# A fused ViT block on 8 cores: TensorE order, load times, GpSimd pacing and token groups of the first two stages changed

## The chip, the cores and the metric
One Trainium2 chip. The same program runs on its 8 cores at once, each with its own two images to finish. The metric is the device time in microseconds of the slowest core. Engines are named as the profile names them: PE (TensorE), ACT (ScalarE), DVE (VectorE), POOL (GpSimd), SP (SyncE, which issues every DMA here).

## What is computed
Sixteen images of 224 x 224 are cut into 784 patches of 8 x 8 each. The reference, cut to what matters:

```python
h = einsum(patches, W) + b                                   # 64 features a token
h = h + retrieved(layernorm(h))                              # test-time memory
h = h + ffn(layernorm(h))                                    # attention + top-2 of 8 experts
# retrieved: keys, queries, values = x@Wk, x@Wq, x@Wv ; alr = sigmoid(x@Wlr + blr) * 0.1
# loss = sum over ALL tokens of alr * mean((lmm(keys) - values)**2), lmm = two residual silu layers
# one AdamW step on the two layers' weights with the loss's gradient, then lmm(queries)
```

The gradient runs over the tokens of all sixteen images. Every core computes it in full, so that no core waits for another; only then does each core carry on with its own two images.

## The kernel before
The 12,544 tokens lie feature-major on 128 partitions: one half of them on partitions 0 to 63, the other half on 64 to 127, 6,272 columns (HALF) in all. The columns are worked through in 13 groups: `GROUP_W` is twelve times 512 and once 128, `GROUP_AT` the column at which each begins. Groups 3 and 4 hold the core's own images (`OWN_GROUP`).

**First stage** (page line by line, g = 0 to 12). PE multiplies the patches by the centred patch weights (`centred`, L756), ACT squares (`squares`), PE averages the squares over the features (`variances`, L750), ACT takes the logarithm and exp(-0.5 x) of it (`deviations`: tiles logv and rs), DVE multiplies (`normalised`, L1626) and writes x1f. PE then turns x1f to token rows (`turn_tokens`, L791), and DVE copies these to x_rows (`token_rows`, L1634). Column 0 of the rows is the learning rate's logit; ACT and DVE make a rate of it in three batches of groups (`BATCHES` = 0 to 3, 4 to 6, 7 to 9; `learning_odds`, `learning_rates`), groups 10 to 12 get theirs by a tanh later. POOL multiplies the rows by the rates (L615), as soon as a batch has its rates.

Each engine runs its own list in a written order. PE's list for group g is `centred(g + 1)`, `turn_tokens(g - 2)`, `variances(g)`; PE works strictly in that order. `centred` has four banks, `variances` a single one, so that `variances(g)` waits for the logarithm of group g - 1. `turn_tokens(g)` waits for `normalised(g)` and for `token_rows(g - 1)`. ACT's list is `squares(g + 1)`, `deviations(g)`. DVE's is `token_rows(g - 2)`, `normalised(g)`. Two things are put in once: the tokens of the own images (`own_tokens`, L782, and h_own, L1661, at g = 2 and 3), and at g = `FOLD_GROUP` the folded weights (`folded_weights` on PE; `scaled_weights` on DVE, L1605 to L1607, then `folded_copies` and `centring` in the next two groups).

**Second stage** (the gradient, again g = 0 to 12). For each group PE computes the error's pre-activations (`pair_error`, the w_kmv rows of L756), turns silu and both gradients to rows (L791 again), hands the gradient back (`handed_back`) and adds the weight gradients of group g - 2 (`gradient`, L807 and L809, in two halves). ACT computes silu, tanh and silu less 1 of both layers. DVE has eight passes over the group: silu_rows (s_rows, L1713), dsum (L1683), dz1f (L1691), slope2 (u, L1725), error (L1728, which raises `kmv_used`), dz2f (L1733), slope1 of the next group (u, L1698), and from g = 3 on a `low_part` of the experts' weights (L1650). `pair_error(g)` waits for `kmv_used` of group g - 1. `gradient` waits for the rows that POOL has multiplied (`x_weighted`).

**SP's list**: the patches in eight parts (`LOAD_FROM`; group 0, 1 and 2 alone, then two groups at a time), each but the first ones paced by `hc_ps`; seven small loads; the experts' first-layer weights mraw (four parts of two DMAs, L565), part k > 0 paced by `dz2_ready` k; and six later loads (rope twice, con twice, w2, wo, L568), paced by `dz2_ready` 4 to 9, so one in each group of the second stage.

After the second stage come the summed gradients (gsum, L1751), the updated weights, the two own images' recall, attention and experts; the change touches nothing of these.

Of the kernel before, what the change touches and what calls it, by code (L numbers as in the profile page):

```python
# [54 lines left out]
HALF = IMAGES * TOK // 2  # L55
WIDE = 512
RECALL_PIECES = [(0, 2), (2, 4), (4, 6), (6, 7)]
GROUP_W = [WIDE] * (HALF // WIDE) + [HALF % WIDE]
GROUPS = len(GROUP_W)
GROUP_AT = [sum(GROUP_W[:g]) for g in range(GROUPS)]  # L60
CHUNK = 128
# [47 lines left out]
BATCHES = [(0, 4), (4, 7), (7, 10)]  # L109
# [57 lines left out]
def vit_block(nc, A):  # L167

    ctx = ExitStack()
    with ctx:  # L170
# [305 lines left out]
        S = {name: sem(name) for name in signals}  # L476
# [35 lines left out]
        def rates_ready(eng, g):  # L512

            if g >= LATE:
                eng.wait_ge(S["late_ready"], 1)
            else:
                eng.wait_ge(S["alr_ready"], 1 + sum(g >= end for _, end in BATCHES))
# [28 lines left out]
        @block.sync  # L546
        def _(sp):
            sp.dma_start(early_w[:], A["ew"]).then_inc(S["early_in"], 16)
            for k in range(PATCH_LOADS):
                a, b = load_columns(k)  # L550
                sp.dma_start(x1f[:, a:b], A["patches"][:, a:b]).then_inc(S[f"patch_in{k}"], 16)

                if k >= 3:
                    sp.wait_ge(S["hc_ps"], LOAD_FROM[k] - 2)
                if k == 4:
                    for dst, src in FIRST_LOADS:
                        sp.dma_start(dst, src).then_inc(S["loaded"], 16)
            for dst, src in SMALL_LOADS:
                sp.dma_start(dst, src).then_inc(S["small_in"], 16)
            for k in range(RAW_PARTS):  # L560
                if k:
                    sp.wait_ge(S["dz2_ready"], k)
                part = slice(k * 2 * PAIRS * PAIR_W // RAW_PARTS, (k + 1) * 2 * PAIRS * PAIR_W // RAW_PARTS)
                for r in halves:
                    sp.dma_start(mraw[r, part], A["w13"][:, part]).then_inc(S[f"raw_in{k}"], 16)  # L565
            for n, (dst, src) in enumerate(LATER_LOADS):
                sp.wait_ge(S["dz2_ready"], RAW_PARTS + n)
                sp.dma_start(dst, src).then_inc(S["later_loaded"], 16)  # L568

            for i in range(OWN):  # L570
                for c in range(2):
                    sp.wait_ge(S["wts_saved"], 2 * i + c + 1)
                    sp.dma_start(wts_rows[i, c, :, 0:width(c)], wts[i][:, tok_cols(c)]).then_inc(S["wts_out"], 16)
                    sp.wait_ge(S["wts_out"], 16 * (2 * i + c + 1))
                    if i == 0 and c == 0:
                        sp.wait_ge(S["pv_ps"], 11 * OWN)
                    for p in range(PAIRS):
                        for at in range(2):
                            sp.dma_start(bw[i][64 * at:64 * at + 64, p, tok_cols(c)],
                                         wts_rows[i, c, 2 * p + at:2 * p + at + 1, 0:width(c)].partition_broadcast(64)  # L580
                                         ).then_inc(S[f"bw_in{i}{c}"], 16)

            for i in range(OWN):
                for c, (t0, t1) in enumerate(CHUNKS):

                    sp.wait_ge(S["out_ready"], 2 * i + c + 1)
                    sp.dma_start(A["out"][:, i * NT + t0:i * NT + t1, :], x2[i][:, t0:t1, :]).then_inc(S["out_sent"], 16)

            sp.wait_ge(S["out_sent"], 16 * 2 * OWN)

        @block.gpsimd
        def _(pool):
# [17 lines left out]
            for g in range(GROUPS):  # L610

                rates_ready(pool, g)
                t, n = 2 * GROUP_AT[g] // CHUNK, 2 * GROUP_W[g] // CHUNK
                block_rows = x_rows[:, t:t + n, 1:D + 1]
                nc.gpsimd.tensor_tensor(block_rows, block_rows, alr_rows[:, t:t + n].unsqueeze(2).broadcast_to([128, n, D]),  # L615
                                        ALU.mult).then_inc(S["x_weighted"], 1)
# [103 lines left out]
        def _(pe):  # L720
# [168 lines left out]
            for g in range(GROUPS):  # L889
                if g + 1 < GROUPS:  # L890
                    centred(g + 1)
                if g >= 2:
                    turn_tokens(g - 2)
                variances(g)
                if g in (OWN_GROUP - 1, OWN_GROUP):
                    own_tokens(g - OWN_GROUP + 1)
                if g == FOLD_GROUP:
                    folded_weights()
# [29 lines left out]
            end = GROUPS - 1  # L928
# [644 lines left out]
        def _(dve):  # L1573
# [79 lines left out]
            for g in range(GROUPS):  # L1653
# [3 lines left out]
                if g in (OWN_GROUP - 1, OWN_GROUP):  # L1657
                    n = g - OWN_GROUP + 1
# [8 lines left out]
                if g == FOLD_GROUP + 2:  # L1667
                    centring()
                for n, (_, end) in enumerate(BATCHES):
                    if g == end + 3:  # L1670
                        learning_rates(n)
            token_rows(GROUPS - 2)
            learning_rates(len(BATCHES) - 1)
            token_rows(GROUPS - 1)

            dve.wait_ge(S["set_done"], 1)
# [39 lines left out]
            for g in range(GROUPS):  # L1716
                w, k = GROUP_W[g], g % 2
# [310 lines left out]

LOAD_FROM = [0, 1, 2, 3, 5, 7, 9, 11, GROUPS]
PATCH_LOADS = len(LOAD_FROM) - 1  # L2030
OWN_GROUP, FOLD_GROUP = 3, 8
OWN_COL = GROUP_AT[OWN_GROUP]
RAW_PARTS = 4

# [107 lines left out]
```

## Time and profile before

| what | us |
|---|---|
| median of 3 runs | 300.37 (299.87 to 300.70) |
| the profiled execution | 300.39 |
| its span, slowest core (7) | 298.4 |
| spans of the 8 cores | 295.1 to 298.4 |
| core 7, first stage: start to the load of the silu tables | 41.3 |
| core 7, second stage: to the summed gradients | 121.1 |
| core 7, the rest | 177.3 |
| PE / DVE / ACT / POOL busy, core 7 | 262.3 / 206.0 / 179.9 / 53.2 |

The profiled execution is as long as the median of the runs. Its time is 2.0 us more than the span of its slowest core, which is what lies around the first and the last instruction. Rows of the timeline give the start in us from the span's start, the duration, the engine, the line, and in brackets the idle time just before and who ended it. PE's fp32 matmuls appear as several records each. "PEclk" is the granted clock of TensorE in tenths of full speed.

### The profile page before, as it was taken

Reading aid. Unit: us, or ns where it says so; the run is one execution under the profiler, and the core shown is the slowest. Engines: PE = TensorE matmul, PEld = TensorE weight load, DVE = VectorE, ACT = ScalarE, POOL = GpSimd, SP = SyncE. Lnnn points to the kernel's source line nnn. Section 1 sums busy time; section 2 is a strip of 40 time slices with the busy share of each in tenths; the row PEclk is TensorE's granted clock in tenths of the full one; section 3 lists DMA queues with packets and bytes.
Section 4 is the critical chain, followed back from the end, with each engine's and each line's share of the span. In section 5 each row is a group of like instructions: output and inputs, shape, how many; then the busy total and the mean of one; then the engine's idle time right before and its main releaser. Section 6 shows DMA issues by size and latency. Waiting matters only on the chain.

```text
span 298.4 us, 8961 instructions; the slowest of 8 cores (295.1 to 298.4 us)
## 1 busy us (share of the span) xinstructions
PE 262.3 (88%) x3738; PEld 162.9 (55%) x3738; DVE 206.0 (69%) x478; ACT 179.9 (60%) x334; POOL 53.2 (18%) x75
## 2 busy tenths in 40 slices
PE   2987787999999999888998799998888995999996
PEld 1244332667755677535884455555456564676663
DVE  2266769878978897657999577645468778355662
ACT  1778677988878883386393446767764372434430
POOL 7001457000000000240020220225022012120321
PEclk9999899999999999899589799999999997799999
DMA  7651201222211000000000000000003410343000
GB/s 164 184 169 27 53 2 34 71 66 73 61 44 58 9 2 5 2 0 2 0 0 1 1 2 0 3 1 2 0 0 92 107 24 1 88 95 65 1 15 12
DMA packets 8087, 11.48 MB, mean 38 GB/s; under 512 B 3088, under 2 KB 5808, under 8 KB 8048
## 3 DMA queue, kind: packets, MB, share of 16 engines
q1 hardware_dynamic: 8048, 10.92, 14.5%
q8 instruction: 29, 0.48, 0.7%
q14 instruction: 10, 0.08, 0.1%
HBM read 10.47 MB, written 0.45 MB: 37 GB/s over the span
## 4 chain that ended last, share of the span: by engine, by line
PE 58%; DVE 12%; ACT 5%; issue 4%; POOL 1%; DVEq 0%; ACTq 0%
PE P L1208 10%; PE P L791 6%; PE P L750 6%; PE P L1075 5%; PE P L807 4%; PE P L1221 3%; PE P L756 3%; PE P L1128 3%; PE P L1115 3%; PE P L1233 2%; ACT pt L1508 2%; DVE sq L1858 2%; PE P L809 2%; PE P L959 1%; POOL st L622 1%
## 5 line engine op out<-in xcount | busy, mean ns | idle before, releaser
L1566 ACT ACTIVATE su<-P 128x448 f32<-128x448 f32 (+3 forms) x48 | 23.8, 498 | 39.5 <-PE P L1208 33.4
L1208 PE MATMUL P<-xm,wmh 128*128 128x448 f32 (+3 forms) x96 | 36.1, 379 | 4.6 <-DVE hh L2003 4.3
L1508 ACT ACTIVATE pt<-P 112x672 f32<-112x672 f32 (+3 forms) x44 | 27.2, 644 | 19.6 <-PE P L1115 19.0
L1208 PE MATMUL P<-xm,wml 128*128 128x448 f32 (+3 forms) x96 | 33.3, 349 | 0.0
L2003 DVE TENSOR_TENSOR hh<-su,P 128x448 f32<-128x448 f32 (+3 forms) x48 | 26.3, 560 | 9.8 <-ACT su L1566 6.7
L1075 PE MATMUL P<-kx,qx 128*112 128x336 f32 (+4 forms) x80 | 27.3, 387 | 3.1 <-DVE mx L1858 2.1
L1208 PEld LDWEIGHTS P<-xm,wmh 128*128 128x128 f32 (+1 forms) x96 | 18.0, 188 | 13.7 <-DVE hh L2003 7.2
L1115 PE MATMUL P<-qx,kx 128*112 128x336 f32 (+2 forms) x88 | 21.8, 343 | 3.7 <-ACT pt L1508 1.9
L807 PEld LDWEIGHTS P<-dz_rows,x_rows 64*64 64x64 f32 x392 | 20.1, 134 | 7.9 <-issue 7.2
L807 PE MATMUL P<-dz_rows,x_rows 64*64 64x128 f32 x392 | 23.9, 271 | 0.2 <-issue 0.2
L1276 ACT ACTIVATE dz_rows<-P 128x512 f32<-128x512 f32 (+1 forms) x26 | 15.0, 576 | 14.4 <-PE P L791 14.4
L1075 PEld LDWEIGHTS P<-kx,qx 128*112 128x112 f32 x80 | 14.8, 193 | 15.1 <-DVE mx L1858 9.2
L809 PEld LDWEIGHTS P<-dz_rows,s_rows 64*64 64x64 f32 x392 | 22.0, 133 | 1.9 <-issue 1.7
L1858 DVE CUSTOM_DVE_ANT_0 sq<-P,con 112x336 f32<-112x336 f32 (+5 forms) x40 | 19.2, 480 | 5.2 <-PE P L1075 4.7
L809 PE MATMUL P<-dz_rows,s_rows 64*64 64x64 f32 x392 | 22.3, 219 | 0.0
L670 POOL TENSOR_SCALAR_AFFINE_SELECT pt<-pt 112x224 f32<-112x224 f32 x28 | 11.0, 395 | 55.4 <-ACT pt L1508 55.4
L1626 DVE SCALAR_TENSOR_TENSOR x1f<-P,bias_tok,rs 128x512 f32<-128x512 f32 (+1 forms) x13 | 9.3, 717 | 16.0 <-ACT rs L1318 16.0
L756 PE MATMUL P<-x1f,w_tok 64*64 64x512 f32 (+1 forms) x52 | 15.4, 687 | 5.2 <-DMA x1f<-in_patches 5.2
L615 POOL TENSOR_TENSOR x_rows<-x_rows,alr_rows 128x512 f32<-128x512 f32 (+1 forms) x13 | 14.3, 1130 | 29.4 <-DVE alr_rows L1643 29.4
L1115 PEld LDWEIGHTS P<-qx,kx 128*112 128x112 f32 x88 | 13.5, 180 | 10.3 <-ACT pt L1508 6.2
L629 POOL MEMSET qx<- 64x3136 f32 x2 | 5.4, 2705 | 74.4 <-DVE nws L1760 74.4
L1208 PEld LDWEIGHTS P<-xm,wml 128*128 128x128 f32 (+1 forms) x96 | 18.2, 190 | 0.7
(219 smaller groups left out, 641.7 us busy)
## 6 DMA issues: line engine op xcount, KB each, us to landing
x1f<-in_patches SPq DMA_DIRECT2D x4, 512.0 KB, 5.3
pt<-wts_rows SPq DMA_DIRECT2D x16, 112.0 KB, 3.3
mraw<-in_w SPq DMA_DIRECT2D x8, 181.0 KB, 3.3
pt<-wts_rows SPq DMA_DIRECT2D x16, 84.0 KB, 3.1
x1f<-in_patches SPq DMA_DIRECT2D x3, 256.0 KB, 4.4
rope<-in_rope SPq DMA_DIRECT2D x2, 294.0 KB, 3.1
con<-in_con SPq DMA_DIRECT2D x1, 416.0 KB, 3.2
w<-in_w SPq DMA_DIRECT2D x1, 384.0 KB, 3.4
```

The source lines that it names most:

```text
L750: ins = mm(P[r, bank, 0:GROUP_W[g]], weights(r), moving[r, :], start=first, stop=last)
L756: ins = mm(P[halves[1 - k], bank, 0:GROUP_W[g]], weights[r, :], moving[r, :], start=first, stop=last)
L791: last = mm(P[c, banks[k], at + j * D:at + (j + 1) * D], src[r, tok], weights(r), start=True, stop=True)
L807: mm(P[x_half, B_GRAD + k, 0:2 * D], x_rows[c, at + t, 1:D + 1], dz[c, t, :], start=opens, stop=closes)
L809: last = mm(P[s_half, B_GRAD + k, 2 * D:3 * D], s1_rows[g % 3][c, t, :], dz[c, t, D:2 * D], start=opens, stop=closes)
L1075: last = mm(flat[0:TP, o:o + wide], qx[i][:, h, qt * TP:(qt + 1) * TP], kx[i][:, h // 2, k0:k0 + wide], start=True, stop=True)
L1115: last = mm(P[0:TP, (m % 2) * 2 + j, 0:q1 - first_q], kx[i][:, hp, kb * TP:(kb + 1) * TP], qx[i][:, 2 * hp + j, first_q:q1], start=True, s ...
L1208: last = mm(P[0:m, b + n % 2, 0:width(c)], w[:, o:o + m], xm[j][:, tok_cols(c)], start=(w is wmh), stop=(w is wml))
L1508: nc.scalar.activation(pt[0:TP, (11 * i + n) % 2, 2 * hp:2 * hp + 2, q0:q1], P[0:TP, b:b + 2, unread:unread + q1 - q0], ACT.Exp, scale=flo ...
L1566: nc.scalar.activation(su[0:r, n % 2, 0:w], P[0:r, 2 + n % 2, 0:w], ACT.Silu).then_inc(S["silu_done"], 1)
L1858: V.tensor_tensor_reduce(masked[f % 2][:, 0:k1 - k0], flat[0:TP, o:o + k1 - k0], con[0:TP, C_SELH - (k1 - k0):C_SELH], 1.0, LOWEST, ALU.ad ...
L2003: V.tensor_tensor(hh[0:r, (8 * j + g) % 4, m % 3, 0:w], su[0:r, m % 2, 0:w], P[0:r, 4 + m % 2, 0:w], ALU.mult).then_inc(S["hh_ready"], 1)
```

## The change
Six edits. (1) The groups are 256, eleven times 512, and 384 columns; still 13, and each group boundary lies 256 columns earlier. (2) On PE, `variances(g)` comes ahead of `turn_tokens(g - 2)`. (3) On DVE, `learning_rates` comes one group earlier, the last batch within the loop. (4) The folded weights come at group 6 instead of 8. (5) SP: mraw's parts are paced by `hc_ps` 10 to 13, the first three later loads by `x1f_ready` 11 to 13, and the last three by nothing. (6) POOL's last six groups (7 to 12) each wait for `kmv_used` 1 to 6 instead of running in one go.

```diff
-GROUP_W = [WIDE] * (HALF // WIDE) + [HALF % WIDE]
+FIRST_W = WIDE // 2
+GROUP_W = [FIRST_W] + [WIDE] * ((HALF - FIRST_W) // WIDE) + [(HALF - FIRST_W) % WIDE]
...
             for k in range(RAW_PARTS):
-                if k:
-                    sp.wait_ge(S["dz2_ready"], k)
+                sp.wait_ge(S["hc_ps"], GROUPS - RAW_PARTS + 1 + k)
...
             for n, (dst, src) in enumerate(LATER_LOADS):
-                sp.wait_ge(S["dz2_ready"], RAW_PARTS + n)
+                if n < 3:
+                    sp.wait_ge(S["x1f_ready"], GROUPS - 2 + n)
                 sp.dma_start(dst, src).then_inc(S["later_loaded"], 16)
...
                 rates_ready(pool, g)
+                if g >= BATCHES[-1][0]:
+                    pool.wait_ge(S["kmv_used"], g + 1 - BATCHES[-1][0])
...
                 if g + 1 < GROUPS:
                     centred(g + 1)
+                variances(g)
                 if g >= 2:
                     turn_tokens(g - 2)
-                variances(g)
...
                 for n, (_, end) in enumerate(BATCHES):
-                    if g == end + 3:
+                    if g == end + 2:
                         learning_rates(n)
             token_rows(GROUPS - 2)
-            learning_rates(len(BATCHES) - 1)
             token_rows(GROUPS - 1)
...
-OWN_GROUP, FOLD_GROUP = 3, 8
+OWN_GROUP, FOLD_GROUP = 3, 6
```

## Rows read from the trace of the kernel before

**Rows 1.** The page: engines' busy time, and the granted clock by slices of 7.5 us

```profile
PE 262.3 (88%) x3738; PEld 162.9 (55%) x3738; DVE 206.0 (69%) x478; ACT 179.9 (60%) x334; POOL 53.2 (18%) x75
...
PEclk9999899999999999899589799999999997799999
```

**Rows 2.** Timeline of ACT, core 7, first stage: four logarithms, then the silu tables

```profile
12.19 0.69 ACT L1287 ACTIVATE logv<-P,eps_ln 128x512 f32<-128x512 f32 x1 [0.18 <-PE P L750]
...
14.13 0.69 ACT L1287 ACTIVATE logv<-P,eps_ln 128x512 f32<-128x512 f32 x1
...
19.81 0.69 ACT L1287 ACTIVATE logv<-P,eps_ln 128x512 f32<-128x512 f32 x1 [0.57 <-PE P L750]
...
40.32 0.37 ACT L1287 ACTIVATE logv<-P,eps_ln 128x128 f32<-128x128 f32 x1 [0.41 <-PE P L750]
...
41.27 1.28 ACT L1347 ACT_TABLE_LOAD   x1
```

**Rows 3.** Timeline of PE, core 7, first stage

```profile
5.25 3.68 PE L756 MATMUL P<-x1f,w_tok 64*64 64x512 f32 x8 [5.25 <-DMA x1f<-in_patches]
...
28.64 0.66 PE L737 MATMUL P<-ws,fraw 64*128 64x64 f32 x4
...
33.90 0.69 PE L791 MATMUL P<-early_w,x1f 64*64 64x64 f32 x32 [2.05 <-DVE x_rows L1634]
...
36.56 1.96 PE L750 MATMUL P<-hsq,mean_w 64*64 64x512 f32 x4
```

**Rows 4.** Groups of instructions by form, core 7, 8 to 42 us (busy, mean ns, idle before)

```profile
L1626 DVE SCALAR_TENSOR_TENSOR x1f<-P,bias_tok,rs 128x512 f32<-128x512 f32 x12 | 9.0, 749 | 16.0 <-ACT rs L1318 16.0
L1287 ACT ACTIVATE logv<-P,eps_ln 128x512 f32<-128x512 f32 x12 | 8.2, 686 | 6.4 <-PE P L750 6.4
...
L1318 ACT ACTIVATE rs<-logv 128x512 f32<-128x512 f32 x12 | 7.6, 630 | 0.4
L1634 DVE COPY x_rows<-P 128x512 f32<-128x512 f32 x11 | 7.4, 669 | 0.0
```

**Rows 5.** Timeline of POOL, core 7, its first and its last batch of L615

```profile
29.10 4.04 POOL L615 TENSOR_TENSOR x_rows<-x_rows,alr_rows 128x512 f32<-128x512 f32 x4 [22.18 <-DVE alr_rows L1643]
...
43.38 7.20 POOL L615 TENSOR_TENSOR x_rows<-x_rows,alr_rows 128x512 f32<-128x512 f32 x6 [1.58 <-DVE alr_rows L1643]
```

**Rows 6.** Timeline of DVE, core 7, first stage: the last of the scaled weights

```profile
32.11 1.05 DVE L1607 TENSOR_SCALAR half_bias<-fraw 128x3 f32<-128x3 f32 x1
```

**Rows 7.** Timeline of DVE, core 7, second stage

```profile
47.34 0.68 DVE L1728 TENSOR_TENSOR error<-P,si 128x512 f32<-128x512 f32 x1
...
48.79 1.53 DVE L1698 SCALAR_TENSOR_TENSOR u<-t,si1m 128x512 f32<-128x512 f32 x1
...
61.00 0.69 DVE L1713 TENSOR_TENSOR s_rows<-P,alr_rows 128x512 f32<-128x512 f32 x1 [0.71 <-PE P L791]
...
90.96 0.69 DVE L1713 TENSOR_TENSOR s_rows<-P,alr_rows 128x512 f32<-128x512 f32 x1
...
97.45 0.69 DVE L1713 TENSOR_TENSOR s_rows<-P,alr_rows 128x512 f32<-128x512 f32 x1 [0.54 <-PE P L791]
...
103.02 0.69 DVE L1713 TENSOR_TENSOR s_rows<-P,alr_rows 128x512 f32<-128x512 f32 x1
```

**Rows 8.** Timeline of ACT, core 0: the silu tables

```profile
41.90 1.28 ACT L1347 ACT_TABLE_LOAD   x1
```

**Rows 9.** Timeline of SP, core 7: one of the later loads

```profile
89.88 0.33 SPq L568 DMA_DIRECT2D w<-in_w  x1
```

**Rows 10.** Windows of 2 us, core 7: busy time by engine, granted clock, DMA share, GB/s

```profile
36.00:38.00 2.00, 2.00 (x36) 0.84 (x28) 0.95 (x3) 1.23 (x3) 0.00 (x0) 0.50 0.00 0
...
90.00:92.00 2.00, 1.97 (x52) 1.03 (x49) 1.80 (x4) 2.00 (x5) 0.00 (x0) 1.00 0.50 152
...
102.00:104.00 2.00, 1.98 (x64) 1.20 (x64) 1.73 (x4) 2.00 (x5) 0.00 (x0) 1.00 0.01 4
```

**Rows 11.** Timeline of PE, core 7: the last group's error begins

```profile
112.27 0.31 PE L756 MATMUL P<-x1f,w_kmv 64*64 64x128 f32 x2
```

## The prediction
> **What bounds the kernel now.** I read the page first, then the timelines of the first two stages, then windows around the loads. The page shows PE busy for 88% [rows 1]; that is an average, and the two stages that the change touches, 0 to 121 us of core 7's 298.4, have different limits. The profiled execution took 300.39 us, as much as the median of the runs (300.37), so terms measured in it can be taken from the median as they are.
>
> First stage. ACT's logarithms show the pace. From the second one at 12.19 to the thirteenth at 40.32 pass 28.1 us, 2.56 a group, while the second and the third are 1.94 apart [rows 2]. What is in between is a ring over two groups: logarithm, exp(-0.5 x), normalise, copy of the rows, 0.69 + 0.63 + 0.75 + 0.67 [rows 4], then the turn (0.69 [rows 3]) and, because PE's list puts the turn first, the variance behind it (about 1.1; its four records took 1.96 at half the clock [rows 3, 10]). That is 4.5 and, with some 0.1 for each of six hand-overs, 5.1 us for two groups: the pace seen. At 33.90 PE has waited 2.05 us for a copy of rows [rows 3]: DVE was held by the scaled weights, three tiny instructions of which the last, 3 elements a partition, took 1.05 us and ended at 33.16, when POOL's first batch ended (33.14) [rows 5, 6]. POOL and a DVE instruction with both sides in SBUF exclude each other. After this wait the granted clock is 0.50 at 36 to 38 us, which is the 1.2 GHz level [rows 10].
>
> Second stage. In quiet groups DVE's copies of s_rows come 5.57 us apart (97.45 to 103.02), and there PE is full; from 90.96 to 97.45 it is 6.49 [rows 7]. In that group w2 is loaded (issued at 89.88 [rows 9]), at 152 GB/s against 4 later [rows 10]. The six intervals from 61.00 to 97.45, in which the later loads are issued, last 36.45 us, 3.0 more than six times 5.57 [rows 7]; on core 0 it is 1.7. I read this as PE's instruction stream being held up by the loads.
>
> **The change, part by part.**
>
> A, first stage. With `variances(g)` ahead, the turn is off the ring. What is left: logarithm, variance, next logarithm (one bank), 0.69 + 1.1 + 0.15 = 1.94, seen between 12.19 and 14.13 [rows 2]. So a group costs 1.94 to 2.56; I take 2.0, by the row that shows this ring alone, and 11 intervals are 22.0. To this come the own tokens, which the change leaves: 14.13 to 19.81 is 5.68 for two groups [rows 2], 1.8 over the ring; the fold on PE, 0.66 plus as much as half of it again [rows 3], 0.9; two exps of the rates, 0.25 each. Sum 25.2; 0.6 more for hand-overs that don't fit, 25.8 against 28.1. The start: group 0 has half the patches to wait for (5.25 [rows 3]; DVE's centred weights are ready at 4.6, so at most 0.6 earlier) and half the matmuls (3.68 for two groups, so 0.9 less): -1.4. The last group has 384 instead of 128 columns: +0.3. The silu tables then load 3.4 us sooner, at 37.9 instead of 41.27. Ends: only the start and the undone DVE wait, -2; the bare ring, -4.5. The fold at group 6 has its weights since before 16 us, and scaled_weights now stands ahead of `learning_rates(0)`, so POOL isn't running beside it: the 1.05 us are gone. Taking the rates a group earlier makes DVE wait for ACT's exp, issued while `normalised` runs: nothing on the path; without this cover it is 0.3 us for each of three.
>
> B, into the second stage. Between the end of the table load (42.55) and the end of the first error (48.02) lie 5.47 us [rows 2, 7]. With 256 columns each of ACT's six passes takes 0.36 instead of 0.57 from start to start, PE's and DVE's are shorter by a third, and POOL no longer stands in the way: 3.65. -1.8.
>
> C, POOL spread. Today its six take 7.20 us in one go [rows 5], and slope1 of the second group beside them takes 1.53 instead of 0.69 [rows 7]. After the change each starts at `kmv_used`, just when DVE goes on to dz2f and slope1, both SBUF only. Each holds DVE for about 1.0 us (4.04 for four [rows 5]). The group behind the first error has no slack: +1.0. The next three have: DVE was idle for 0.71 before s_rows at 61.00 [rows 7] and 0.2 before dsum; +0.1 each. In the last two a low_part fills this gap: +0.6 each. Together 2.5, less 0.84 for today's slope1, less 0.6 since dsum and dz1f of the 256 group are half as long: +1.0. Behind the waiting POOL stands only the clearing of qx, wanted at 125 us, and PE's `gradient` wants group 7's rows eight groups later. Ends: -0.8 (all hidden) and +5.2 (nothing hidden).
>
> D, loads. Core 7 gets back 3.0. The 3.1 MB now arrive from about 26 to 44 us, beside a PE list with less than half the instructions a microsecond and then beside groups 0 and 1, in which PE waits anyway; I leave 0.4 of the cost there: -2.6. SP's order is as before, and it does nothing else then: fourteen issues, the first of mraw no longer free but behind a `hc_ps` that is reached while the small loads are still being issued; `small_in` and `later_loaded` are waited for much later. Ends: 0 and -3.0.
> The Trainium skill (Runtime: NRT & Kernel Launch, Instruction fetch mechanics) says that an engine fetches the next 16 KiB block of its instructions over a DMA queue of its own while it executes the present one, and that this is mostly hidden. By that sentence the sum would have 0 for D. The 6.49 us group with the load beside it speaks for the load costing PE something; no row here shows the fetch itself.
>
> E, the tail. 384 instead of 128 columns in the last group, which began at 112.27 with 0.31 us passes [rows 11]; from there on PE is full to the summed gradients, so it pays half a group: 5.57/2 = 2.8, of which 0.2 falls into small gaps: +2.6.
>
> Sum for core 7: -3.4 - 1.8 + 1.0 - 2.6 + 2.6 = -4.2. Core 0 loads its tables at 41.90 [rows 8], so A gives it 0.6 more, but the loads cost it only 1.7, so D gives 1.2 to 1.4 less; its span would be 298.0 - 3.6 = 294.4, core 7's 294.2. The rest of the kernel (177 us) is untouched. 294.3 plus the 2.0 around the span: **296.2 us**, with 294 to 298 as this case's own range.
>
> **Rivals.**
> - POOL makes DVE the bound. DVE's passes sum to about 4.6 us a group from error to error, with a low_part 5.2, with POOL's 1.0 then 5.6 to 6.2 against PE's 5.57. If waiting instructions drift so that POOL catches both dz2f and slope1, C is nearer to +4: 299.2 us. For: slope1's 1.53 us. Against: idle gaps of 0.7 to 0.9. 12%.
> - The loads' excess has another cause and stays and stays: D is 0, 298.8 us on core 7. Against: 5.57 in the quiet groups of every core. 8%. This is what the Trainium skill's section would lead one to expect.
> - The first stage hardly quickens, because the turn, still ahead of `centred(g + 2)`, holds up the squares instead of the variance: A is -2, 297.6. 10%.
> - Better than forecast: the ring is bare and POOL hidden, -4.5 and -0.8 in A and C: 293.3. 8%.
> - Slower than before. One mechanism: 3.1 MB in a burst starve PE at the hand-over of the stages; PE idles for some 2 us, as at 32 to 34, and the clock drops to its lower level, as at 36 to 38, but now where PE is the bound, and the last loads without pacing do it again. Each time 2 us of waiting and 6 us at some 0.7 of the speed, 2 more: 8 in all, 304. It decides against the kernel from 4.2 us on, that is from two such stops. For: the clock did fall after a 2 us wait. Against: the patches came in without such a stop. 8%.
> - The main case: 54%.
>
> **The numbers.** The range 292.8 to 299.4 leaves out the slower rival and a bit at either side. A measurement of this kernel tells 0.3% (0.9 us) from no change. Faster by more than that (under 299.5): 0.86; same 0.05; slower 0.09.
>
> **What would show it.** Logarithms 1.95 to 2.2 us apart outside the own tokens and the fold; no PE wait near 2 us in the first stage, and no clock of 0.5 at its end; the tables loading at 37 to 39 us; the first error 3.7 us after them; six separate POOL instructions, with one dz2f or slope1 of up to 1.6 us beside each; s_rows 5.57 apart from the seventh group on, on every core; 2.6 us more from the last group's start to gsum. The forecast is wrong if the logarithms stay at 2.5, if the intervals of the first six s_rows exceed 6, or if a PE wait on nothing appears between 25 and 45 us.

## The result and the profile after

The changed kernel takes 295.32 us (median of 4 runs, 294.9 to 295.54), the kernel before in the same session 300.12 (299.26 to 300.7): a ratio of 0.984 [0.981, 0.987] (in brackets the 95% interval), 4.8 us less. 296.2 was forecast, 292.8 to 299.4 as the range. The profiled execution took 295.45 us, its slowest core (0) 293.5. In some executions the cores of one die run at a lower granted clock and the time is longer; some medians further down hold such executions, the ratios don't, and I go by the ratios.

The view of the cores, of the changed kernel, shows the slowest core and the one that was slowest before:

```profile
core 0: 293.5 us, clock 0.946
...
core 7: 292.8 us, clock 0.958
```

**First stage.** The timeline of ACT, core 0, answers to [rows 2, 8]:

```profile
12.15 0.69 ACT L1290 ACTIVATE logv<-P,eps_ln 128x512 f32<-128x512 f32 x1 [0.81 <-PE P L753]
...
14.09 0.69 ACT L1290 ACTIVATE logv<-P,eps_ln 128x512 f32<-128x512 f32 x1
...
16.55 0.68 ACT L1290 ACTIVATE logv<-P,eps_ln 128x512 f32<-128x512 f32 x1
...
19.10 0.68 ACT L1290 ACTIVATE logv<-P,eps_ln 128x512 f32<-128x512 f32 x1
...
25.86 0.68 ACT L1290 ACTIVATE logv<-P,eps_ln 128x512 f32<-128x512 f32 x1
...
35.46 0.58 ACT L1290 ACTIVATE logv<-P,eps_ln 128x384 f32<-128x384 f32 x1 [0.38 <-PE P L753]
...
36.84 1.28 ACT L1350 ACT_TABLE_LOAD   x1
```

The bare ring of 1.94 us now sets the pace (12.15 to 14.09). The two own-token groups take 2.46 and 2.55. The reader should look for the distance from the second logarithm to the table load: 36.84 - 12.15 = 24.69, and it is 24.69 to 24.72 on all eight cores, where before it was 28.94 to 29.96 (29.08 on core 7). PE waits for a copy of rows only at the end of the stage (0.54 us, just before the tables), no longer for 2.05 us in its midst, and the page's granted clock, which dipped to 0.8 in one slice of this stage [rows 1], has no dip left:

```profile
PEclk9999999999999999995598599999999996899999
```

What did differ by core is the start. These are PE's first matmuls on core 0 and then on core 1 (timeline of PE; the bracket is the wait before):

```profile
4.98 1.12 PE L759 MATMUL P<-x1f,w_tok 64*64 64x256 f32 x4 [4.98 <-DMA x1f<-in_patches]
...
6.92 1.12 PE L759 MATMUL P<-x1f,w_tok 64*64 64x512 f32 x2 [0.82 <-DMA x1f<-in_patches]
```

```profile
4.65 2.24 PE L759 MATMUL P<-x1f,w_tok 64*64 64x256 f32 x6 [4.65 <-DVE bias_tok L1602]
```

Core 0 waits 0.82 us for its second load, core 1 doesn't, and the second logarithm comes at 12.15 on the one and 10.21 on the other (the last section has the other part of this difference): three cores have it at 10.1 to 10.3, one at 11.0, four at 11.6 to 12.4 (before: 11.4 to 12.6).

**Into the second stage.** Timeline of DVE, core 0, around the first error, answering to [rows 7]:

```profile
41.24 0.42 DVE L1727 SCALAR_TENSOR_TENSOR u<-t,si2m 128x256 f32<-128x256 f32 x1 [1.02 <-ACT si2m L1386]
...
42.14 0.42 DVE L1730 TENSOR_TENSOR error<-P,si 128x256 f32<-128x256 f32 x1 [0.47 <-PE P L753]
...
43.01 1.53 DVE L1700 SCALAR_TENSOR_TENSOR u<-t,si1m 128x512 f32<-128x512 f32 x1
...
48.07 1.53 DVE L1700 SCALAR_TENSOR_TENSOR u<-t,si1m 128x512 f32<-128x512 f32 x1
```

The first error starts 5.30 us after the table load's start on every core (before: 6.6, 6.07 on core 7). slope1 takes 1.53 us, 0.69 when nothing is beside it; POOL is beside it, released by the error:

```profile
42.71 1.29 POOL L618 TENSOR_TENSOR x_rows<-x_rows,alr_rows 128x512 f32<-128x512 f32 x1 [7.29 <-DVE error L1730]
...
47.51 1.54 POOL L618 TENSOR_TENSOR x_rows<-x_rows,alr_rows 128x512 f32<-128x512 f32 x1 [3.52 <-DVE error L1730]
```

The twelve intervals between s_rows on core 0 are 4.66, 5.06, 5.42, 5.57, 5.94, 5.72, 5.09, 5.55 and then 5.57, but for the last; it and the tail (timeline of DVE):

```profile
93.95 0.69 DVE L1715 TENSOR_TENSOR s_rows<-P,alr_rows 128x512 f32<-128x512 f32 x1
...
99.52 0.69 DVE L1715 TENSOR_TENSOR s_rows<-P,alr_rows 128x512 f32<-128x512 f32 x1
...
104.81 0.56 DVE L1715 TENSOR_TENSOR s_rows<-P,alr_rows 128x384 f32<-128x384 f32 x1
...
114.20 0.35 DVE L1753 TENSOR_TENSOR gsum<-gparts,P 128x192 f32<-128x192 f32 x1
```

Seven cores look like this, give or take 0.2 us in one interval. Core 7 doesn't: its first two intervals are 6.31 and 5.21. Timeline of PE, core 7, silu turned to rows for the second group, 32 matmuls of one line of the kernel:

```profile
43.08 0.67 PE L794 MATMUL P<-con,si 64*64 64x64 f32 x26
...
45.21 0.28 PE L794 MATMUL P<-con,si 64*64 64x64 f32 x4 [1.46 <-issue]
```

After 26 of the 32, with their operands there and no semaphore between them, PE stood still for 1.46 us: a wait on nothing. SP, core 7 (timeline), had issued everything from mraw on in one burst, and the windows show what was still under way (busy time of PE, PEld, DVE, ACT, POOL; clock, DMA share, GB/s):

```profile
29.59 6.10 SPq L565 DMA_DIRECT2D mraw<-in_w  x8
...
35.74 1.03 SPq L569 DMA_DIRECT2D rope<-in_rope  x2
...
37.95 0.67 SPq L569 DMA_DIRECT2D w<-in_w  x1
```

```profile
42.00:44.00 2.00, 1.55 (x34) 0.95 (x35) 1.90 (x3) 1.00 (x3) 1.29 (x1) 1.00 0.97 295
44.00:46.00 2.00, 0.79 (x14) 0.34 (x13) 0.43 (x2) 1.16 (x3) 0.00 (x0) 1.00 0.60 219
```

**The account.** Times from the timelines; core 7's row for C is core 0's, since its own intervals hold the stall.

| step | forecast (core 7; core 0) | core 7 | core 0 |
|---|---|---|---|
| A first stage, to the table load | -3.4; -4.0 | -4.95 | -5.06 |
| B to the end of the first error | -1.8 | -1.0 | -1.55 |
| C POOL spread | +1.0 | -0.3 | -0.3 |
| D loads: excess gone / new stall | -2.6; -1.3 | -3.3 / +1.8 | -1.7 / 0 |
| E last group, tail | +2.6 | +2.6 | +2.5 |
| the rest | 0 | -0.4 | +1.5 |
| span | -4.2; -3.6 | -5.6 | -4.5 |

C is what is left between the end of the first error and the last s_rows: 63.97 us before on core 0, 1.67 of it over the intervals of undisturbed groups; 62.25 after, 0.24 of it from the last group's width; 62.01 against 62.30. The same reckoning gives core 7's D: 65.62 less 62.30.

### The profile page after: what moved, and what is told of

The parts are those of the page before. It is cut to its first block, busy times and chain, and to the rows that moved or that the text cites. A ratio compares the mean times of both kernels' runs of the same rounds, so it can differ in the third digit from the quotient of the medians.

```text
span 293.5 us, 8967 instructions; the slowest of 8 cores (288.5 to 293.5 us)
## 1 busy us (share of the span) xinstructions
PE 262.5 (89%) x3738; PEld 164.5 (56%) x3738; DVE 205.7 (70%) x478; ACT 179.1 (61%) x334; POOL 54.3 (19%) x75
## 4 chain that ended last, share of the span: by engine, by line
PE 57%; DVE 13%; ACT 5%; issue 4%; POOL 1%; DVEq 0%; ACTq 0%
PE P L1211 10%; PE P L753 6%; PE P L794 6%; PE P L1078 6%; PE P L810 4%; PE P L1131 4%; PE P L1224 3%; PE P L1118 3%; PE P L759 3%; PE P L1236 2%; ACT pt L1511 2%; DVE sq L1860 2%; PE P L812 2%; POOL st L625 1%; PE P L829 1%
## 5 line engine op out<-in xcount | busy, mean ns | idle before, releaser
L1569 ACT ACTIVATE su<-P 128x448 f32<-128x448 f32 (+3 forms) x48 | 23.8, 498 | 39.4 <-PE P L1211 33.4
L1078 PE MATMUL P<-kx,qx 128*112 128x336 f32 (+4 forms) x80 | 28.5, 406 | 1.9 <-DVE mx L1860 0.8
L810 PEld LDWEIGHTS P<-dz_rows,x_rows 64*64 64x64 f32 x392 | 19.4, 134 | 10.2 <-issue 9.8
L618 POOL TENSOR_TENSOR x_rows<-x_rows,alr_rows 128x512 f32<-128x512 f32 (+2 forms) x13 | 15.4, 1203 | 48.9 <-DVE error L1730 27.0
L1078 PEld LDWEIGHTS P<-kx,qx 128*112 128x112 f32 x80 | 15.9, 209 | 15.2 <-DVE mx L1860 7.6
L810 PE MATMUL P<-dz_rows,x_rows 64*64 64x128 f32 x392 | 22.5, 271 | 0.0
L1279 ACT ACTIVATE dz_rows<-P 128x512 f32<-128x512 f32 (+2 forms) x26 | 15.0, 576 | 11.5 <-PE P L794 11.4
L812 PEld LDWEIGHTS P<-dz_rows,s_rows 64*64 64x64 f32 x392 | 21.2, 133 | 0.7 <-issue 0.7
L759 PE MATMUL P<-x1f,w_tok 64*64 64x512 f32 (+2 forms) x52 | 15.6, 698 | 5.8 <-DMA x1f<-in_patches 5.8
L1118 PEld LDWEIGHTS P<-qx,kx 128*112 128x112 f32 x88 | 14.2, 189 | 10.3 <-ACT pt L1511 6.5
L1290 ACT ACTIVATE si<-P,fraw 128x512 f32<-128x512 f32 (+2 forms) x26 | 17.3, 664 | 1.5 <-PE P L753 1.4
L1629 DVE SCALAR_TENSOR_TENSOR x1f<-P,bias_tok,rs 128x512 f32<-128x512 f32 (+2 forms) x13 | 9.4, 720 | 12.2 <-ACT rs L1321 12.0
```

Of the source, the lines that this page charges most:

```text
L759: ins = mm(P[halves[1 - k], bank, 0:GROUP_W[g]], weights[r, :], moving[r, :], start=first, stop=last)
L810: mm(P[x_half, B_GRAD + k, 0:2 * D], x_rows[c, at + t, 1:D + 1], dz[c, t, :], start=opens, stop=closes)
L812: last = mm(P[s_half, B_GRAD + k, 2 * D:3 * D], s1_rows[g % 3][c, t, :], dz[c, t, D:2 * D], start=opens, stop=closes)
L1078: last = mm(flat[0:TP, o:o + wide], qx[i][:, h, qt * TP:(qt + 1) * TP], kx[i][:, h // 2, k0:k0 + wide], start=True, stop=True)
L1118: last = mm(P[0:TP, (m % 2) * 2 + j, 0:q1 - first_q], kx[i][:, hp, kb * TP:(kb + 1) * TP], qx[i][:, 2 * hp + j, first_q:q1], start=True, s ...
L1569: nc.scalar.activation(su[0:r, n % 2, 0:w], P[0:r, 2 + n % 2, 0:w], ACT.Silu).then_inc(S["silu_done"], 1)
```

## The experiments

My theory after the result: the order on PE carries the gain; the loads moved their cost instead of losing it, because a backlog of loads holds up PE's stream of instructions at a fixed point of its list; the narrow first group is worth nothing much, since it gives at the start what the last takes. The rivals: the loads or the groups carry it; the stall of core 7 is chance or POOL's doing.

**One part undone at a time.** The order first:

```diff
-                variances(g)
                 if g >= 2:
                     turn_tokens(g - 2)
+                variances(g)
```

> The changed kernel with the turn again ahead of the variance in PE's list; all else as changed. Theory (the turn was on a ring over two groups): logarithms 2.3 to 2.6 us apart again instead of 1.95 to 2.6, silu tables 2.5 to 4 us later than in the changed kernel (36.8), time some 298 us, that is 0.990 to 0.996 of the kernel before. Rival (the first stage gained by the fold's new place, away from POOL, and the half first group): tables less than 1 us later, 295.5 to 296.3 us.

Measured: 299.46 us (10 runs), ratio 0.998 [0.995, 1.001], above the 0.990 to 0.996 that I expected: on three cores PE's wait on nothing is there as well (0.91, 1.19 and 1.46 us). From the second logarithm to the table load it is 28.13 us on all eight cores, 3.4 more than with the change. So the order carries the larger part of the gain. Core 1's ACT and, below it, its PE (timelines) show how:

```profile
11.93 0.69 ACT L1290 ACTIVATE logv<-P,eps_ln 128x512 f32<-128x512 f32 x1 [0.81 <-PE P L753]
...
40.06 1.28 ACT L1350 ACT_TABLE_LOAD   x1
```

```profile
30.52 0.69 PE L794 MATMUL P<-early_w,x1f 64*64 64x64 f32 x32 [1.34 <-DVE x_rows L1637]
```

The turn again waits 1.34 us for a copy of rows, and the variance stands behind it.

The loads, paced by the second stage's errors as before:

```diff
             for k in range(RAW_PARTS):
-                sp.wait_ge(S["hc_ps"], GROUPS - RAW_PARTS + 1 + k)
+                if k:
+                    sp.wait_ge(S["dz2_ready"], k)
...
-                if n < 3:
-                    sp.wait_ge(S["x1f_ready"], GROUPS - 2 + n)
+                sp.wait_ge(S["dz2_ready"], RAW_PARTS + n)
```

> The changed kernel with the loads paced as before (mraw by dz2f 1 to 3, later loads by dz2f 4 to 9). Theory (loads hold up PE's instructions): intervals of s_rows from the sixth group on 0.3 to 1 us over 5.57 in two to four groups of each core, 1 to 3 us in all; no PE wait of 1.5 us on nothing around 44 us; slowest core 0.5 to 1.5 us longer than changed, 296 to 297 us. Rival (the excess was not the loads'): intervals stay 5.57, time 295.3 within 0.4.

Measured: 295.17 us, 0.983 [0.977, 0.988]: no difference from the changed kernel, where I had expected 296 to 297. The traces do differ. The first interval is 4.66 on all eight cores, so the stall of core 7 is gone; later intervals of 6.0 to 6.5 are back on seven cores, and from the table load to gsum it is 77.7 (core 0) to 79.75 us (core 6). With the change it is 77.7 to 77.9 on seven cores and 79.59 on core 7. The worst core pays the same either way, and the metric goes by the slowest. D as I priced it, a gain for the metric, is not there.

POOL without its waits:

```diff
-                if g >= BATCHES[-1][0]:
-                    pool.wait_ge(S["kmv_used"], g + 1 - BATCHES[-1][0])
```

> The changed kernel without POOL's waits, so that its last six run in one go right after the last batch of rates, at 37.8. Theory (a lock between POOL and DVE's passes with both sides in SBUF; spreading it cost 0.84 at slope1 in each of six groups, mostly hidden): slope1 of groups 2 to 6 takes 0.69 instead of 1.53, the first two groups lose up to 1 us at slope1 and slope2 instead; second stage within 0.8 us of the changed kernel's 77.4, time 294.5 to 296. Rival (spread POOL bounds DVE): 292 to 294. Rival (the spread is a gain): over 296.

Measured: 294.72 us, 0.982 [0.978, 0.987]. Where nothing disturbs them the intervals are 4.60, 4.63, 5.33 and then 5.57 (cores 6 and 7), 0.60 us less from the first to the last s_rows than with the spread, and 0.4 less counted from the table load, since the first rows come 0.18 later: the working had 2.5 less the 0.84 of slope1 for spreading the six out, 1.7, about three times as much. But five cores now stall in the first interval (7.52 at worst). PE, core 0, timeline:

```profile
42.09 0.67 PE L792 MATMUL P<-con,si 64*64 64x64 f32 x26
...
45.61 0.28 PE L792 MATMUL P<-con,si 64*64 64x64 f32 x4 [2.85 <-issue]
```

The same 26 matmuls, the same place, on cores 0, 1, 3, 4 and 5 (2.85, 1.46, 1.19, 1.19, 2.03 us). The place is no chance, and POOL's waits don't bring it about: a fixed place in the list speaks for the fetching of instructions. On cores 0 and 5 the granted clock falls to 0.50 right behind the stop, for some 3 us.

The groups:

```diff
-GROUP_W = [FIRST_W] + [WIDE] * ((HALF - FIRST_W) // WIDE) + [(HALF - FIRST_W) % WIDE]
+GROUP_W = [WIDE] * (HALF // WIDE) + [HALF % WIDE]
```

> The changed kernel with the groups of before, twelve of 512 and one of 128. Theory (half a group less at the start saves 1.4 in the first stage and 1.6 in the first error, and half a group more at the end costs 0.3 and 2.5): logarithm 1 some 1 to 1.4 us later, tables 0.8 to 1.2 later, first error another 1.2 to 1.6 later, tail from the last s_rows to gsum 2.3 shorter; sum near 0, 295 to 296. Rival (the split carries a large part of the gain): 297 or more.

Measured: 295.11 us, 0.984 [0.980, 0.989]: the new widths are worth nothing. From the second logarithm to the tables it is 0.9 us shorter (23.8), the first error 0.75 later (6.05), the tail 2.3 shorter (7.43), and core 3, with nothing in its way, needs 77.26 us to gsum against 77.71. Of these 1.3 us the start gives back 0.6 (the second logarithm comes at 11.81 us in the mean of the cores instead of 11.25), and the rest goes in PE's waits on nothing: core 0 stalls for 1.86 us, its clock is 0.50 from 45 to 51 us (7.02 and 7.15 in the first two intervals), and three cores wait 0.34 to 0.89 us at 111 to 113 us.

**The order alone**, put into the kernel before (the same three lines as above, the other way round):

> The kernel before with the variance ahead of the turn in PE's list and nothing else. Theory (the order carries most of the gain): silu tables some 3.4 us after the second logarithm sooner than before, so at 37.5 to 39 on the cores instead of 40.3 to 42.5; second stage as before, 77.7 to 80; time 296 to 297.5. Rival (order only pays with the fold moved away from POOL): tables less than 1.5 us sooner, 298.5 or more.

Measured: 296.44 us, 0.987 [0.983, 0.992], so some 3.9 of the 4.8 us. ACT, core 7 (timeline):

```profile
11.89 0.69 ACT L1287 ACTIVATE logv<-P,eps_ln 128x512 f32<-128x512 f32 x1
...
36.47 1.28 ACT L1347 ACT_TABLE_LOAD   x1
```

24.58 us between the two, against 29.08. The excess of the loads stays here (intervals up to 6.5, 78.2 to 80.3 us from tables to gsum).

**The fold** (u_fold) back at group 8 and the rates a group later (`FOLD_GROUP = 8`, `learning_rates(n)` at `g == end + 3`, the last batch behind the loop):

> The changed kernel with the folded weights at group 8 and the rates one group later, as before. Theory (POOL beside the scaled weights holds DVE for about 2 us, but with the variance ahead of the turn only part of that reaches the logarithms): from the second logarithm to the tables 25.0 to 26.5 us instead of 24.7; first error some 0.3 us nearer to the tables, since the last rates no longer stand ahead of the rows; time 295 to 296.5. Rival (the fold's place is a large part): 27 us or more, 297 or more.

Measured: 0.986 [0.980, 0.993]; tables 24.97 to 24.99 us after the second logarithm, 0.3 more. DVE, core 0, timeline: the scaled weights lie beside POOL's batch again [rows 6],

```profile
27.75 1.05 DVE L1609 TENSOR_SCALAR w_w1t<-fraw 128x64 f32<-128x64 f32 x1
...
28.72 1.05 DVE L1610 TENSOR_SCALAR half_bias<-fraw 128x3 f32<-128x3 f32 x1
```

and now these 2 us cost 0.3, because the turn that they delay no longer holds up the variance. The expected gain at the first error went the other way: it came 6.10 us after the tables, 0.8 later, since the rates behind the last copies of rows put off everything that DVE does next. So I put 0.3 us down to the earlier fold and 0.8 to the earlier rates, though both were undone at once; they are small and real in the trace, too small for the total to show.

**POOL in DVE's gap (pool_gap).** Each of the last six waits until slope1 of the next group is done, and the later ones until the low_part is:

```diff
-                    pool.wait_ge(S["kmv_used"], g + 1 - BATCHES[-1][0])
+                    k = g - BATCHES[-1][0]
+                    if k < 3:
+                        pool.wait_ge(S["slope1"], k + 2)
+                    else:
+                        pool.wait_ge(S["weights_split"], k - 2)
```

> The changed kernel with POOL's last six groups started in another gap of DVE: behind slope1 (groups 7 to 9) or behind low_part (10 to 12), when DVE goes on to two passes that read PSUM, instead of behind the error. Theory (only DVE passes with both sides in SBUF wait for POOL): slope1 takes 0.69 in all groups, from the tables to gsum 77.0 to 77.4 instead of 77.7; time 294.3 to 295.2. Rival (POOL holds any DVE pass): s_rows or dsum take 1.5 us, no gain.

Measured: 294.53 us, 0.980 [0.975, 0.985]. slope1 is down to 0.68 and 0.69, and from tables to gsum core 7 takes 77.23 instead of 77.71: 0.5 us for nothing but the place of POOL's six. Core 7, DVE and POOL (timelines):

```profile
43.24 0.68 DVE L1704 SCALAR_TENSOR_TENSOR u<-t,si1m 128x512 f32<-128x512 f32 x1
```

```profile
44.07 1.04 POOL L622 TENSOR_TENSOR x_rows<-x_rows,alr_rows 128x512 f32<-128x512 f32 x1 [8.42 <-DVE u L1704]
```

Three cores stall in the first interval (6.90, 6.05, 6.03), and the ratio's interval overlaps the change's, so the total doesn't show the 0.5.

**More loads.** w2 is loaded six more times into its own place, one load in flight, one in each of six groups, in the changed kernel:

```diff
+                if n >= 6:
+                    sp.wait_ge(S["later_loaded"], 16 * n)
+                    sp.wait_ge(S["dz2_ready"], n - 1)
```

> The changed kernel with six more loads of w2 (384 KB each, the same data again), one in each of the groups 5 to 10 of the second stage. Theory (large loads hold up PE's instruction stream): waits of PE on nothing in the midst of its lists, 0.3 to 1.5 us over 5.57 in two to five groups of each core, from the tables to gsum 78.5 to 80.5 instead of 77.7. Rival (loads cost nothing): every interval of s_rows from the eighth on 5.57 and 77.7.

Measured, a single run: 297.73 us. Tables to gsum 78.8 to 83.5 us instead of 77.7, more than the 80.5 expected at most. On cores 4 to 7 1.5 to 2.6 us of this is the stall in the first interval, which comes before any of the added loads; cores 0 to 3, without it, have 78.8 to 82.5. DVE, core 1, timeline:

```profile
81.63 0.69 DVE L1718 TENSOR_TENSOR s_rows<-P,alr_rows 128x512 f32<-128x512 f32 x1 [0.47 <-PE P L797]
...
88.92 0.69 DVE L1718 TENSOR_TENSOR s_rows<-P,alr_rows 128x512 f32<-128x512 f32 x1 [1.79 <-PE P L797]
```

A group of 7.29 us with one such load beside it (issued at 86.08), against 5.57; PE's waits on nothing beside the added loads go up to 1.65 us. Nothing was added here but transfers of data that are in place already, so a load does slow PE down, which the prediction had only read off a coincidence.

**The burst moved ahead.** mraw and the later loads right behind the last patches, the small loads last:

```diff
             for k in range(RAW_PARTS):
-                sp.wait_ge(S["hc_ps"], GROUPS - RAW_PARTS + 1 + k)
+                sp.wait_ge(S["hc_ps"], 7)
...
-            for n, (dst, src) in enumerate(LATER_LOADS):
-                if n < 3:
-                    sp.wait_ge(S["x1f_ready"], GROUPS - 2 + n)
+            for dst, src in LATER_LOADS:
                 sp.dma_start(dst, src).then_inc(S["later_loaded"], 16)
```

> The changed kernel with mraw and all six later loads issued right behind the last patches, ahead of the seven small loads, so that they pass from about 20 to 37 us. Theory (PE's next instructions come late only where much traffic meets a part of its list that runs fast or waits for nothing else): no wait of 1 to 3 us in the turn of the second group of the second stage on any core (it was there on one of eight in the changed kernel, on more in runs of its variants), second stage 77.7 on every core; first stage 0 to 0.5 us longer. Time 294.3 to 295.2. Rival (the burst costs wherever it lies): the first stage is 1 us or more longer on several cores, time 295.3 or more.

Measured: 294.98 us, 0.980 [0.976, 0.984]. The stall after 26 silu turns is gone, and on six cores another is there, of 0.19 to 0.90 us, after the first few matmuls of a turn of tokens, at 35 to 38 us. The first error comes 5.56 to 6.51 us after the tables (5.30 with the change), so from the tables to gsum no core has the 77.7 expected (78.0 to 79.5). The stall moved with the burst.

Then with POOL in the gap as well:

> The same with POOL's last six in the gap behind slope1 and low_part. Theory: from the tables to gsum 77.2 us on all cores, time 293.8 to 294.8. Rival (POOL's place makes no difference in the time): as the kernel with early loads alone, within 0.2.

Measured: 295.54 us, 0.983 [0.978, 0.988]. Waits on nothing of 0.34 to 1.17 us on seven cores at that place, the first error 5.45 to 7.61 us after the tables: the two gains don't add, as the stall is as large as what POOL's place gives, and on two cores (0 and 2) the granted clock falls to 0.50 behind it. And with the groups of before (`GROUP_W` as in the groups' diff):

> The same with the groups of before, twelve of 512 and one of 128. Theory (half a group less at the start gives 0 to 1.2 us by chance of the first loads' landing, half a group more at the end costs 0.45 in the second stage and 0.85 from the second logarithm to the tables): from the tables to gsum 76.8, tables at 35 to 36 on all cores and never at 37, time 293.4 to 294.6. Rival (the smaller first group is worth its price): 0.5 us or more above the kernel with 256, 512, 384.

Measured: 296.87 us, 0.985 [0.980, 0.990]; waits on nothing of 0.57 to 3.69 us. Core 2, PE (timeline) and windows:

```profile
34.47 0.58 PE L795 MATMUL P<-early_w,x1f 64*64 64x64 f32 x24
...
38.74 0.49 PE L795 MATMUL P<-early_w,x1f 64*64 64x64 f32 x8 [3.69 <-issue]
```

```profile
36.00:38.00 2.00, 0.00 (x0) 0.00 (x0) 0.00 (x0) 0.69 (x1) 0.00 (x0) 0.76 0.22 47
38.00:40.00 2.00, 1.26 (x12) 0.51 (x11) 0.71 (x2) 0.00 (x0) 0.00 (x0) 0.50 0.01 1
```

PE is idle for 3.69 us and then works at 0.50 of its clock, and the first error comes 11.9 us after the tables: the mechanism of my slower rival. Five of the eight cores (0, 1, 2, 4 and 6) have it here, with waits of 1.26 to 3.69 us and first errors 8.7 to 11.9 us after the tables.

**What PE waited for.** The view of the DMA queues names one that carries instructions (q8), in pieces of 0.02 MB. Over the span it has 29 of them, 0.48 MB; PE has 3738 matmuls and 3738 weight loads, 7476 in all, and 0.48 MB over 7476 is 64 bytes each, so I take q8 for PE's. First core 7 of the changed kernel, 36 to 43 us (no line of q8) and 43 to 44 us; then core 6, which didn't stall, 36 to 43 us (columns: packets, MB, busy share of the DMA engines):

```profile
q1 hardware_dynamic: 648, 1.67, 100.4%
...
q1 hardware_dynamic: 128, 0.28, 83.9%
q8 instruction: 1, 0.02, 5.7%
```

```profile
q1 hardware_dynamic: 653, 1.67, 98.0%
q8 instruction: 1, 0.02, 1.1%
```

On core 7 PE's next piece came only after 43.0 us, PE stood still from 43.75 and went on at 45.21. On core 6 it came between 40.5 and 41, and PE passed the same place at 43.7 without a stop. In the version without POOL's waits core 0 has no piece from 36 to 43 either and one between 43 and 44 (the wait of 2.85 ended at 45.61). In early_gap_512 core 2 got its piece between 36 and 37 and went on at 38.74. The loads' own queue took 93 to 100% of the DMA engines' time until then. The Trainium skill (Runtime: NRT & Kernel Launch, Instruction fetch mechanics) says that the next block is fetched over the engine's own queue while the present one runs, and that this is "mostly hidden". The pieces and the fixed place agree with the block; the 1.46, 2.85 and 3.69 us are where it was not hidden.

The same can be read on every core of all fourteen traces. A piece is 16384 bytes, so 256 instructions of 64 bytes. Between 15 and 118 us PE has 119 waits on nothing of 0.15 us or more, 17 of them in the kernel before. Each stands after 677, 925, 1177, 1683, 1935 or more of PE's matmuls and weight loads, in steps of some 250 or a multiple of it (the profile doesn't count the semaphore waits in the list), and in 114 of the 119 PE goes on 2.2 to 2.9 us after the last piece on q8 began (3.0 to 3.7 in the other five). What differs is when that piece comes. In the changed kernel it begins 2.3 to 4.5 us after PE has entered the block before, on the seven cores that pass, and 6.7 us after it on core 7; without POOL's waits 2.9 to 4.6 us on the three that pass and 6.1 to 7.8 on the five that stop. Why one core's piece is late behind the same loads and another's isn't stays open.

**The test of that reading**, and the best version: early_gap with a queue that is kept shallow (shallow), so that each pair of mraw loads and each later load waits for the one before it to have landed, and the small loads go in the middle:

```diff
+                if k == 1:
+                    for dst, src in SMALL_LOADS:
+                        sp.dma_start(dst, src).then_inc(S["small_in"], 16)
+                sp.wait_ge(S[f"raw_in{k}"], 16 * 2)
             for n, (dst, src) in enumerate(LATER_LOADS):
+                if n:
+                    sp.wait_ge(S["later_loaded"], 16 * n)
                 sp.dma_start(dst, src).then_inc(S["later_loaded"], 16)
```

> The kernel with early loads and POOL in the gap, but with a shallow queue: SP waits for each pair of mraw's loads, and then for each later load, to land before it issues the next; the small loads go between. The traffic is the same, from 20 to some 55 us, at most 0.4 MB of it outstanding. Theory (what makes PE wait on nothing is the backlog of loads in front of its next block of instructions): no such wait over 0.5 us on any core up to 52 us, where the same kernel without the waits had 0.3 to 1.2 us on seven of eight cores; first error at 5.3 to 5.6 after the tables instead of 5.5 to 7.6; from the tables to gsum 77.2 to 78; time 293.2 to 294.6. Rival (any load beside the list costs, by its bytes): waits of 0.3 to 1 us on most cores again, 295 or more.

Measured: 293.86 us (7 runs), 0.974 [0.970, 0.978], below the change's 0.984 [0.981, 0.987] and early_gap's 0.983 [0.978, 0.988]. No wait of PE on nothing from 15 to 56 us on any core, the first error at 5.30 or 5.31, first intervals of 4.54 and 4.80 on all eight. The bytes are the same, the kernel is otherwise early_gap but for the place of the small loads. SP, core 6 (timeline), then core 7's DMA queues, 36 to 43 us:

```profile
18.34 7.32 SPq L563 DMA_DIRECT2D mraw<-in_w  x4
...
39.26 3.34 SPq L571 DMA_DIRECT2D rope<-in_rope  x2
...
54.82 0.33 SPq L571 DMA_DIRECT2D wo<-in_wo  x1
```

```profile
q1 hardware_dynamic: 272, 0.67, 33.4%
q8 instruction: 1, 0.02, 0.8%
```

The DMA engines are busy for a third of the time instead of all of it, and PE's piece comes between 39 and 40; on all eight cores it begins 0.9 to 3.4 us after PE has entered the block before. It is not all gone: after 56 us PE still has five waits on nothing of 0.17 to 0.29 us, each at the end of a block, and core 2's intervals have one of 6.06 at the end, whose cause stays open.

## Why the prediction came out as it did

The sign and the size held (-4.8 measured, -4.2 forecast, inside the range), but four of the five terms were off, one of them in its sign. On core 7 A to D missed by -1.55, +0.8, -1.3 and +1.1 us; on core 0, the slowest, 1.5 us that stood in no step hid most of what the terms had too little. That the total came out so near is in part luck. (In the working, 294.3 plus 2.0 is 296.3 and not 296.2; nothing hangs on it.)

- **A, mis-sized: -3.4 forecast, -4.95.** The mechanism was right, and both the order undone and the order alone show it. The step that failed is "a group costs 1.94 to 2.56; I take 2.0", with its additions. The ring ran at its bare 1.94 (0.7 less in eleven groups), the own tokens cost 0.67 less than before (5.01 for two groups against the 5.68 that I took over unchanged: the same turn stood in the ring there too, since the order alone gives 5.01 as well and the order undone 5.68), of the 0.5 for the exps and the 0.6 of margin hardly anything was there (one interval of 2.06). The fold's 0.9 was right (an interval of 2.87). In all 23.3 us instead of 25.8. The start gave 0.6 on core 7 instead of 1.4; it goes by when the first loads land and by how long PE's first matmuls stay slow (last section).
- **B, mis-sized: -1.8 forecast, -1.0 on core 7.** The step that failed is the 3.65 us, which was 4.45. I priced narrower passes and forgot that a first stage that ends sooner leaves its last rows to do. On core 0 PE's turns wait for copies of rows (0.54 and 0.47), ACT 0.32 for the last logits, DVE 1.02 for silu less 1 and 0.47 for PE; the last two stand in the rows above.
- **C, wrong in sign: +1.0 forecast, -0.3.** The lock beside slope1 is there in each of the six groups, as forecast, and costs DVE 0.84 us in five and 0.63 in the last, where I had about 1.0. But most of it is absorbed: against POOL in one go 0.4 to 0.6 us of the six holds reached the last s_rows. The step that failed is "The group behind the first error has no slack", at +1.0, and the 0.6 for each of the last two: the first two intervals grew by 0.06 and 0.43, the fifth and sixth by 0.37 and 0.15, and the two behind them together were 0.50 shorter. The Trainium skill (SBUF — State Buffer, SBUF: two separate sides) calls the pair of ports that GpSimd shares with VectorE an exclusive lock for a whole instruction; slope1's 1.53 against 0.69 agrees, and with POOL beside passes that read PSUM its own 1.29 to 1.54 us became 1.04.
- **D, right in its cause, wrong in its yield on core 7: -2.6 forecast, -1.5.** The excess went (all intervals 5.57 from the ninth on, but for the narrower last), so the rival that it has another cause is refuted, by the added loads too. But the step "beside a PE list with less than half the instructions a microsecond" took the number of instructions for what matters. What matters is when the next block's fetch gets through, and behind 3 MB of queued loads it came too late on some cores. Core 7 paid 1.8 us of its 3.3 back, and the old pacing gives the same time in total.
- **E, right:** +2.5 to 2.6.
- **The slower rival** didn't come about, but its mechanism did. A PE wait on nothing between 25 and 45 us and a first interval above 6, both named as signs against the forecast, appeared on core 7 (1.46 and 6.31 us), without a fall of the clock and once only; it took two such stops to decide. In the versions the clock's fall to 0.50 came with such a stop on twelve cores: two without POOL's waits, one with the groups of before, two with more loads, two in early_gap and five in early_gap_512. I put 8% on it; this and the five cores of eight with a stall in the version without POOL's waits say that it was nearer than that.
- **The rival of the squares** (the turn in front of `centred(g + 2)`) is refuted by the logarithms 1.94 apart.
- **The rest, taken for untouched:** core 0 took 178.9 us for it instead of 177.4 and so became the slowest. This is not in any step.

## What to carry to other kernels

In a pipeline written out by hand, find the instruction that closes the ring and put in front of everything else on its engine what the ring waits for; here two exchanged calls gave 3.9 of 4.8 us. A large load costs an engine with a long list of instructions more than bandwidth: keep few bytes queued, each load waiting for the last, and look in the trace for waits on nothing at one fixed place. When the time is that of the slowest of eight cores, a cost that is moved from several cores to one is no gain, so read the account on every core before a part is called useful.

## What the runs showed that I had not expected

**One core in eight with a low clock.** In the profiled executions of six of the thirteen changed versions one core (in one of them two) spends 178.7 to 179.4 us behind gsum instead of 175.7 to 177.8, at a mean clock of 0.945 to 0.947, and it is another one each time: core 0 of the changed kernel, core 5 of pool_gap, core 4 of u_fold, core 6 of shallow. In four of the six it is the slowest core, so it decides the time. The windows of 160 to 172 us of the changed kernel, core 0 and then core 3:

```profile
160.00:172.00 12.00, 11.38 (x54) 6.34 (x52) 6.70 (x26) 3.92 (x7) 3.02 (x8) 0.59 0.00 1
```

```profile
160.00:172.00 12.00, 10.38 (x76) 6.01 (x77) 9.19 (x38) 5.56 (x10) 2.12 (x6) 1.00 0.00 0
```

In the attention, core 0's clock is 0.59 where core 3 has 1.00; it does 54 matmuls in 12 us, core 3 76, though core 3 is 2 us further on. Every other core has 0.85 to 0.89 in the window of 148 to 160 us, in that of 160 to 172, or in both; only core 0's is so deep. Why it falls on one core and not on the next I have not settled; no experiment here aimed at it.

**Slow matmuls at the start.** With the granted clock at 1.00, two records of 512 columns take 1.09 us on core 0 until 12.1 us and 0.65 from 12.98 on; on core 1 they take 0.61 from 9.23 on. What ends this is open. It is part of the 1.94 us by which core 0's second logarithm is later than core 1's; 0.82 of them is the wait for the second load.
